# A two-layer graph convolution on one core: where W1l is loaded, where W2 is transposed, and a run of products ahead of the first work

## The edit

Three things. TensorE multiplies a tile of ones by itself fourteen times before its first work. W1l is loaded as soon as the first small gather has landed, ahead of the third and fourth pieces of x, where it had been loaded behind all of x. The four transposes of W2 (T 4 to 7) and their copies leave the head and stand in strip 0's aggregation at t = 10, 12, 14 and 16, in other PSUM banks (3 and 4); the store of the transposed weights follows the spill of strip 0 instead of preceding it. As the head's list of pieces gets shorter by four, its 25 windows are spread over 20 pieces and not 24.

```diff
+    RUN_UP = 14
@@ first_plan
-            rest += [("T", k) for k in range(4, WBANKS)]
             after = {8: [("M", 0)], 10: [("P", 0)], 11: [("S", 0)], 12: [("D", 0)], 13: [("O", 0), ("S", 1)],
-                     15: [("L", 0), ("S", 2)], 17: [("J", 0), ("S", 3)], 19: [("S", 4)], len(rest) - 1: [("R", 1)]}
+                     15: [("L", 0), ("S", 2)], 17: [("J", 0), ("S", 3)], 18: [("S", 4)], len(rest) - 1: [("R", 1)]}
@@
-        TURNS = [(what, n) for what, n in FIRST if what in "TX"]
+        HEAD_TURNS = [(what, n) for what, n in FIRST if what in "TX"]
+        TURNS = HEAD_TURNS + [("T", k) for k in range(4, WBANKS)]
@@ step_plan
+                if build and s == 0 and t in (10, 12, 14, 16):
+                    pieces.append(("T", 4 + (t - 10) // 2, 0.5))
@@ SyncE
             for i, (a, b) in enumerate(XPIECES):
                 if i == XFIRST:
+                    sp.wait_ge(near_in[0], 16)
+                    sp.dma_start(w1_in[:, 0], w1l.rearrange("(m p) f -> p m f", p=P)).then_inc(w_in[1], 16)
                     sp.wait_ge(gathered, 32)
                 sprayed(x_in[:, a:b, :], node_rows(x, a * T, b - a), x_in_at[i])
-            sp.dma_start(w1_in[:, 0], w1l.rearrange("(m p) f -> p m f", p=P)).then_inc(w_in[1], 16)
@@
                 load_xs(0)
-                store_weights()
                 sp.wait_ge(window_stored, WPS)
                 spill(0)
+                store_weights()
@@ ScalarE, copy_weights (in step 0 now: elif what == "T": copy_weights(n))
-                A.copy(w1T[:, to, :] if to < 2 * FT else w2T[:, to - 2 * FT, :], bank[EARLY[at % 2]])\
+                A.copy(w1T[:, to, :] if to < 2 * FT else w2T[:, to - 2 * FT, :], bank[(EARLY if k < 4 else HID)[at % 2]])\
@@ TensorE, turn_weights (in step 0 now: elif what == "T": turn_weights(n))
+                if k == 4:
+                    pe.wait_ge(early_stored, HOIST * HT)
-                    ins = M.transpose(bank[EARLY[at % 2]][:, i * P:(i + 1) * P], tile, ident)
+                    ins = M.transpose(bank[(EARLY if k < 4 else HID)[at % 2]][:, i * P:(i + 1) * P], tile, ident)
@@ TensorE, step, "A" and "H" of strip 0
-                                pe.wait_ge(early_copied, len(TURNS))
+                                pe.wait_ge(early_copied, len(HEAD_TURNS if build else TURNS))
-                                pe.wait_ge(early_stored, HOIST * HT)
+                                pe.wait_ge(early_copied, len(TURNS))
@@ TensorE, before everything
+            def run_up():
+
+                pe.wait_ge(ones_ready, 2)
+                for _ in range(RUN_UP):
+                    mm(bank[BUILT[1]][:, 0:P], ones, ones)
+
+            run_up()
             pe.wait_ge(ident_ready, 1)
```

More of the change, by code:

```diff
@@ L1098, in step @@
                         store_window(s + 1, n)
+                    elif what == "T":
+                        copy_weights(n)
                     elif what == "B":
@@ L1152, in _ @@
                 first(AFTER)
+                for k in range(4, WBANKS):
+                    copy_weights(k)
                 act.wait_ge(low_ready, NSPLIT)
@@ L1314, in step @@
                         sum_window(s + 1, n)
+                    elif what == "T":
+                        turn_weights(n)
                     elif what == "R":
@@ L1436, in _ @@
                 first(AFTER)
+                for k in range(4, WBANKS):
+                    turn_weights(k)
                 pe.wait_ge(window_stored, WPS)
```

## What the kernel has to compute

```python
def sage_conv(x, edge_index, Wl, bl, Wr):
    src, dst = (edge_index[0], edge_index[1])
    msg = x[src]
    agg = jax.ops.segment_sum(msg, dst, num_segments=N_NODES)
    cnt = jax.ops.segment_sum(jnp.ones((edge_index.shape[1],), x.dtype), dst, num_segments=N_NODES)
    agg = agg / jnp.maximum(cnt, 1.0)[:, None]
    return agg @ Wl.T + bl + x @ Wr.T

h = sage_conv(x, edge_index, W1l, b1l, W1r)      # 256 -> 512
h = jax.nn.relu(h)
out = sage_conv(h, edge_index, W2l, b2l, W2r)    # 512 -> 256
return _layernorm(x + out, axis=-1)
```

## The kernel as it stood

| | before |
|---|---|
| median of three runs | 531.98 us (531.07 to 533.59) |
| profiled execution, its time | 531.27 us |
| profiled execution, its span | 529.4 us |
| TensorE (PE) busy | 503.7 us, 95% of the span |
| VectorE (DVE) busy | 256.6 us, 48% |
| ScalarE (ACT) busy | 166.7 us, 31% |
| DMA, read and written | 43.45 MB in all, 161, 109 and 196 GB/s in the first three fortieths of the span |
| chain that ended last | PE 86%, DMA 6% (W1l's load alone 3%), DVE 3%, ACT 3% |

### Profiler output for the unedited kernel

How to read it: one execution, slowest core, us unless ns; L and a number is a source line. 1 busy time by engine, 2 the same in 40 slices (tenths; PEclk the granted TensorE clock), 3 DMA queues, 4 the chain that set the end, 5 groups by cost and what they waited for, 6 DMA issues and landing times.

```text
span 529.4 us, 6738 instructions
## 1 busy us (share of the span) xinstructions
PE 503.7 (95%) x2619; PEld 286.0 (54%) x2619; DVE 256.6 (48%) x567; ACT 166.7 (31%) x312; POOL 47.1 (9%) x40
## 2 busy tenths in 40 slices
PE   3888789999999999999999999999999999999995
PEld 3554455445544544554445444545966666666665
DVE  4775666647754865576465344301142264233232
ACT  2357743432243334334423332211233032111111
POOL 5601103001200400030001000100000000000000
PEclk9989999999999999999999999999999999999999
DMA  6581181018231200210030003000549623211111
GB/s 161 109 196 27 34 341 69 0 31 297 58 152 45 71 0 21 75 31 1 23 94 1 0 19 81 19 10 25 142 128 334 238 75 90 59 50 43 55 39 40
DMA packets 23711, 43.45 MB, mean 82 GB/s; under 512 B 3280, under 2 KB 20810, under 8 KB 22907
## 3 DMA queue, kind: packets, MB, share of 16 engines
q1 hardware_dynamic: 21713, 41.53, 26.5%
q0 software_dynamic: 896, 0.90, 0.8%
q10 hardware_dynamic: 1066, 0.53, 0.3%
HBM read 24.85 MB, written 18.10 MB: 81 GB/s over the span
## 4 chain that ended last, share of the span: by engine, by line
PE 86%; DMA 6%; DVE 3%; ACT 3%; issue 1%; SPq 1%; POOL 0%; ACTq 0%; DVEq 0%
PE bank L1199 85%; DMA counts<-in_L_gnn_W1l 3%; DMA work<-z_rows 1%; ACT parts L1077 1%; DMA counts<-in_dst,counts 1%; ACT counts L1084 1%; DVE work L779 1%; DMA counts<-in_dst 1%; SPq L464 1%; DVE counts L801 1%; DVE parts L786 1%; DMA work<-in_src,chunk_index 0%; ACT counts L1062 0%; PE bank L1363 0%; ACT counts L1070 0%
## 5 line engine op out<-in xcount | busy, mean ns | idle before, releaser
L1199 PE MATMUL bank<-counts 128*128 128x500 f32 (+3 forms) x450 | 188.7, 551 | 4.1 <-ACT counts L1070 2.9
L1199 PE MATMUL bank<-counts,parts 125*128 125x500 f16 (+1 forms) x700 | 144.9, 351 | 1.3 <-ACT counts L1084 1.3
L779 DVE TENSOR_TENSOR work<-work 128x1024 f16<-128x1024 f16 (+4 forms) x164 | 108.5, 708 | 68.9 <-PE bank L1199 68.9
L1199 PE MATMUL bank<-parts,counts 125*125 125x512 f16 (+1 forms) x650 | 135.6, 371 | 0.9 <-DVE parts L786 0.9
L1084 ACT CAST counts<-bank 128x500 f16<-128x500 f32 (+1 forms) x157 | 89.5, 576 | 126.6 <-PE bank L1199 126.5
L1199 PEld LDWEIGHTS bank<-parts,counts 125*125 125x125 f16 x650 | 87.3, 136 | 49.2 <-DVE parts L786 1.8
L1199 PEld LDWEIGHTS bank<-counts 128*128 128x128 f32 (+1 forms) x450 | 75.7, 188 | 58.0 <-issue 48.6
L1199 PEld LDWEIGHTS bank<-counts,parts 125*128 125x128 f16 x700 | 61.5, 97 | 56.2 <-issue 2.9
L1199 PEld LDWEIGHTS bank<-work 128*128 128x128 f16 x625 | 48.3, 100 | 57.6 <-issue 39.1
L1199 PE MATMUL bank<-work 128*128 128x125 f16 x625 | 61.4, 222 | 3.5 <-ACT counts L1084 2.1
L1011 DVE SCALAR_TENSOR_TENSOR work<-bank,udegree,work 125x256 f32<-125x256 f32 x25 | 12.1, 483 | 77.0 <-PE bank L1199 55.0
(11 more groups left out here) (110 smaller groups left out, 210.9 us busy)
## 6 DMA issues: line engine op xcount, KB each, us to landing
counts_strips<-counts SPq DMA_DIRECT2D x2, 3125.0 KB, 12.8
counts<-counts_strips SPq DMA_DIRECT2D x1, 6250.0 KB, 22.1
z_rows<-counts SPq DMA_DIRECT2D x25, 120.0 KB
work<-z_rows SPq DMA_DIRECT2D x5, 600.0 KB
work<-residual_rows SPq DMA_DIRECT2D x25, 120.0 KB
out_dram<-work SPq DMA_DIRECT2D x25, 120.0 KB
xs<-in_x SPq DMA_DIRECT2D x6, 480.0 KB
residual_rows<-xs SPq DMA_DIRECT2D x5, 480.0 KB
```

The source lines that it names most:

```text
L779: return V.tensor_tensor(hot[:, at % 2, 0:pairs, :, 0:r], each, mine, ALU.is_equal)
L1199: return M.matmul(o, a, b, start=start, stop=stop)
```

## Measured

New time over old: 1.0033, so close to no change.

| | before | changed |
|---|---|---|
| median of 20 runs | 531.98 us (530.07 to 534.62) | 533.89 us (531.37 to 536.13) |
| ratio to before | | 1.0033, 95% interval 1.0019 to 1.0047 |
| profiled execution, time and span | 531.27, 529.4 us | 536.13, 534.3 us |

The kernel became slower by 0.33%, some 1.8 us, where 2.5 us less had been forecast. The profiled execution of the changed kernel is its slowest of 20; the one of before lies 0.7 us under its median. So the two traces differ by 4.9 us, more than the medians do, and of that difference only what the experiments confirm is taken as the change's. One of the 35 further executions of the kernel before, beside the first group of experiments, took 886.06 us at a mean granted clock of 0.56; it is in no ratio.

What follows compares the result with a forecast made beforehand. TensorE, busy for 95% of the span, was taken as the bound, so only its idle time in the head could be gained. Terms of 1.7, 0.6 and 0.2 us summed to 2.5 us: 529.5 us, range 527.4 to 532.0 us.

Steps and rivals of the forecast that it cites:

- The wait of 2.02 us for W1l: Head: loading W1l early removes TensorE's wait and frees at most 2.7 us for x's last piece; net 1.7 us gained.
- The 2.5 us ahead of that subtraction: Head: the gain from W1l's early load before 0.8 us for the gathers is taken off, leaving 1.7 us.
- The gathers were to lose 0.8 us: Head: W1l now runs beside the gathers and slows them, by up to 1.7 us; 0.8 us taken.
- W2's move was to gain 0.6 us: Head's end loses ScalarE-paced idle of 1.13 and 1.35 us; aggregation pays four times about 0.5 us; 0.6 us gained.
- The products of ones were to gain 0.2 us: Start of the head: run while TensorE is idle, they may speed the first counts by some 0.2 us.
- The way to a slower kernel that was named: Head and aggregation: gathers lose 1.7 us, denser windows wait for VectorE, W2 costs 2 us; 533.0 us; slower given 0.06.

Runs made afterwards that it cites:

- first group of experiments: Kernel before with W1l early alone (0.9993), W2's move alone (1.0037) or products of ones alone (1.0003); changed kernel with W1l put back (0.9999).

## Looking back

### Why the prediction was wrong

The main cause of the measured outcome: TensorE runs at its lower clock where it costs time, in the head and at the start of strip 0's aggregation, and the change's own savings, which should have paid for more than that, come to about nothing. The granted clocks below are shares of the full clock, means over a run where no stretch is named. With products of ones put into five of TensorE's waits, and the changed order otherwise kept, the ratio to before went from 1.0033 (1.0019 to 1.0047) to 1.0006 (0.9991 to 1.0022). In the 20 runs of the changed kernel the one at a mean granted clock of 0.996 took 531.4 us, those at 0.992 and 0.993 took 532.4 to 534.0 us, and those at 0.984 and 0.985 took 535.4 to 536.1 us. The seven kernels that begin with the products of ones show the same between kernels. Their clock and time, each a mean over the runs, are 0.986 and 535.4 us with the windows as far apart as before, 0.990 and 533.8 us for the changed kernel, 0.993 and 532.4 us with the products of ones alone in the old order, 0.993 and 532.9 us with W1l put back, and 0.996 to 0.997 and 531.8 to 532.3 us for the three with filled waits. Where the low clock strikes is to be seen in its profiled execution: at 39 to 46 us the granted clock was 0.55 behind a wait of 2.59 us, and at 70 to 74 us it was 0.57, so that the first sixteen products of the aggregation took 5.20 us and not 3.55. Against the profiled execution of the kernel with W2's move alone, in which TensorE has the same order of work, the changed one's first sums of the aggregation are 5.30 us late: 1.44 us came with the late last piece of x, 2.3 us in the low stretch behind the maximum, and 1.65 us in that at the aggregation. The Trainium skill, "TensorE: Matmul & The Clock Gate", Part 1, says that "the default state is throttled, and activity releases the throttle". The traces agree in part: the low stretches quoted here all stand behind a wait of TensorE, but with W1l put back the engine was busy for 14.59 of the 16 us from 10 to 26 us at a clock of 0.57, and with five waits filled the same code ran at 0.995 in some executions and at 0.999 in others.

The mean clock doesn't order the runs of the kernel before. Of 34 runs of it, taken beside the first four variants, 22 had 0.997 or more; ten of them took 530.3 to 531.5 us and twelve 533.3 to 534.7 us. None of the twelve has a trace, and what made them slower is open; such runs widen the intervals here.

Point by point, in the order of the forecast:

- The wait of 2.02 us for W1l was to go and at most 2.7 us were to be freed for the last piece of x; less 0.8 us for the gathers, 1.7 us gained. This is the step that failed. The 2.5 us ahead of that subtraction, more than the wait itself, are worked out from no row. The wait of 2.02 us went, but W1l had been queued behind all of x and had never delayed it: with W1l early alone the last maximum began at 34.48 us, against 34.49 us. TensorE then waited 2.19 us for that maximum and reached it 0.33 us earlier, not 2.02. And the lower clock, which in the kernel before had struck ahead of the maximum in time that TensorE would have waited anyway, now struck behind it: four float32 products took 3.64 us and not 1.94. W1l early alone measured 0.9993 of before (0.9974 to 1.0013).
- The gathers were to lose 0.8 us to W1l. In the changed kernel's profile the second gather took 3.97 us against 2.55 us, but with W1l early alone 2.51 us, and in the four other profiles with W1l early 2.52 to 2.94 us. Putting W1l back into the changed kernel gave 0.9999 (0.9978 to 1.0020), but not by this: in its profile the last maximum began even later, at 37.83 us, held up by TensorE at the lower clock. What share W1l has in the lost clock stays open.
- W2's move was to gain 0.6 us. Mis-sized, and half the story. In the profile of that part alone the head ended 2.25 us earlier, and the aggregation paid 2.0 us, four times 0.44 us for transposes among it, so 0.25 us were gained. Yet its median was slower, 1.0037 (1.0012 to 1.0063), with seven of twelve runs at 534.3 to 537.1 us, six of them at a clock of 0.991 to 0.994.
- The products of ones were to gain 0.2 us. The first counts took 0.46 us and not 0.73, and came out 0.27 us earlier. Alone they measured 1.0003 (0.9980 to 1.0026). What was left out: in two profiles TensorE, at full clock by then, waited 1.7 and 2.0 us for x and fell back to the lower clock, once from 12 to 16 us and once from 11 to 25 us.
- The forecast had no term for the clock, although the kernel before already showed 0.61 at 35 to 39 us behind its own wait.
- The way to a slower kernel that was named (gathers slowed, windows waiting for VectorE, W2 paid in the aggregation; 533.0 us) has its three signs in the profile: 3.97 us, waits of 1.87 and 1.36 us, and 0.44 us four times. But with the windows as far apart as before the waits for VectorE went and the kernel was slower still, 1.0063 (1.0043 to 1.0083). And with the waits filled the changed order (1.0006) and the order of before (1.0010) took the same time within their intervals. So the denser windows and W2's new place are not the loss of themselves. The slow gather did cost that one execution about 1.4 us, but five of six profiles with W1l early don't have it; its share in the median is not measured.

What stays open is which of the three parts brings the low clock, and by how much. The kernels with W2's move measured from 0.9999 to 1.0063, the three without it 0.9993, 1.0003 and 1.0010. That points to W2's move; but putting W1l back, with W2's move kept, gave 0.9999, and so points to W1l. The changed kernel with W2 alone put back was not run. The two groups of runs with five waits filled lie 2 us apart, as much as the effect itself, and only one execution of each kernel has a trace.

### What to carry to other kernels

Before a load is moved forward, ask what the engine will wait for next: here the next input landed too late, so that a wait of 2.0 us came back as one of 2.2 us a few pieces later. A wait of TensorE costs its length and then, in some executions, a stretch at half clock. What that stretch costs depends on what follows: ahead of a further wait it can be free (at most 0.33 us ahead of the maximum here), behind the last wait it is paid in full (3.64 us and not 1.94 for four products). Where medians move by less than 0.5%, look at the time and mean granted clock of every run before reading one trace, which can be the fastest or the slowest execution.

### Not expected of the hardware

- Runs of one kernel came in groups: with five waits filled, seven runs at 530.8 to 531.3 us with a mean clock of 0.997 to 0.999, five at 532.6 to 533.4 us with 0.995, and none between.
- Warming TensorE early is not lasting: with products of ones from 1.7 to 6.4 us and a wait of 1.96 us at 8.8 us, the granted clock was 0.57 from 10 to 26 us.
- The granted clock reads 1.00 in the first 20 us of the kernel before, while eight transposes at 8 us took 1.95 us and eight at 10 us 1.91 us; behind the products of ones each eight took 1.07 us in the changed kernel. The record does not show the slow start, and so mean clocks of kernels with and without products of ones first don't compare.
- Fourteen useless products at the start cost nothing that could be measured, 1.0003 (0.9980 to 1.0026), nor did 30 more in the waits of the old order, 1.0010 (0.9994 to 1.0026), or 37 in those of the changed one, 1.0006 (0.9991 to 1.0022).
